# Attention of a language-model layer: another order of TensorE's steps within a turn

**Trace summary.** One profiled execution on the slowest core, in us unless ns is written; L12 is line 12 of the kernel. 1 busy time (PEld: TensorE's weight loads), 2 busy tenths in 40 slices (PEclk: granted clock), 3 DMA queues, 4 the chain that ended last, 5 costly groups with the idle time before them and its releaser, 6 DMA issues. The chain is left out here.

```text
span 4578.3 us, 78805 instructions
## 1 busy us (share of the span) xinstructions
PE 4153.1 (91%) x21924; PEld 2847.3 (62%) x21924; DVE 2922.0 (64%) x6361; ACT 1757.8 (38%) x3345; POOL 1726.6 (38%) x2014
## 2 busy tenths in 40 slices
PE   2998799899989968999999999999988999999999
PEld 1665665566556646666666666666665666666666
DVE  4443422222222227777777777777777999999998
ACT  0222112221222115555555555555554444444444
POOL 5440144443444343333333333333333443444343
PEclk8555899999999989999999999999999999999999
DMA  2221100100010000010000000000001111111111
GB/s 76 62 62 51 28 28 28 37 27 27 27 37 27 23 20 28 28 31 28 29 29 29 30 27 31 27 31 27 31 26 40 46 46 45 45 46 47 45 45 41
DMA packets 190668, 164.74 MB, mean 36 GB/s; under 512 B 36241, under 2 KB 187794, under 8 KB 190610
## 3 DMA queue, kind: packets, MB, share of 16 engines
q1 hardware_dynamic: 181138, 153.83, 10.9%
q0 software_dynamic: 4096, 4.20, 0.5%
q10 hardware_dynamic: 5376, 5.97, 0.4%
HBM read 96.82 MB, written 67.11 MB: 36 GB/s over the span
## 5 line engine op out<-in xcount | busy, mean ns | idle before, releaser
L1347 PE MATMUL ps_gu<-w_gu,ff_xqt 128*128 128x352 f32 x2048 | 641.4, 466 | 0.9 <-ACT ff_xqt L1306 0.9
L1347 PEld LDWEIGHTS ps_gu<-w_gu,ff_xqt 128*128 128x128 f32 x2048 | 380.4, 191 | 203.8 <-issue 3.0
L918 POOL TENSOR_SCALAR_AFFINE_SELECT at_probs<-at_probs 128x2048 f32<-128x2048 f32 x128 | 256.6, 2005 | 625.8 <-ACT at_probs L987 625.8
L762 DVE TENSOR_TENSOR x<-ps_y,xb 128x1024 f32<-128x1024 f32 x32 | 39.2, 1225 | 687.7 <-PE ps_y L722 687.7
L722 PE MATMUL ps_y<-w,hid 128*128 128x256 f32 x2048 | 474.8, 395 | 0.8 <-ACT hid L672 0.8
L1003 PE MATMUL ps_tr<-ident,at_stack 128*128 128x128 f32 x3072 | 433.6, 277 | 35.6 <-ACT at_qt L931 31.9
L705 PE MATMUL ps_h<-x1t,w 128*128 128x512 f32 x1024 | 449.3, 597 | 0.0
L722 PEld LDWEIGHTS ps_y<-w,hid 128*128 128x128 f32 x2048 | 407.7, 201 | 61.2 <-ACT hid L672 1.6
L1003 PEld LDWEIGHTS ps_tr<-ident,at_stack 128*128 128x128 f32 x3072 | 342.9, 141 | 106.2 <-ACT at_qt L931 55.2
L1373 PE MATMUL ps_dn<-w_dn,ff_hqt 128*128 128x256 f32 (+1 forms) x1536 | 379.2, 389 | 1.9 <-ACT ff_hqt L1330 1.9
L1144 DVE TENSOR_REDUCE at_neg_max<-ps_s 128x8 f32<-128x1024 f32 x256 | 313.4, 1224 | 104.8 <-PE ps_s L1060 103.4
(11 more groups left out here) (203 smaller groups left out, 8124.0 us busy)
## 6 DMA issues: line engine op xcount, KB each, us to landing
residual<-emb SPq DMA_DIRECT2D x128, 128.0 KB, 1.7
res_in<-residual SPq DMA_DIRECT2D x32, 512.0 KB, 4.3
mixed<-h_out SPq DMA_DIRECT2D x32, 512.0 KB, 3.2
at_h_in<-mixed SPq DMA_DIRECT2D x128, 128.0 KB, 2.0
at_h_again<-mixed SPq DMA_DIRECT2D x128, 128.0 KB, 2.2
attended<-at_h_new SPq DMA_DIRECT2D x128, 128.0 KB, 2.0
ff_h_in<-attended SPq DMA_DIRECT2D x128, 128.0 KB, 2.0
ff_h_again<-attended SPq DMA_DIRECT2D x128, 128.0 KB, 2.1
```

The source lines that it names most:

```text
L918: nc.gpsimd.affine_select(out=probs[s][:, :, :], in_=probs[s][:, :, :], compare_op=ALU.is_ge, fill=0.0, base=0, pattern=[[0, N_HEAD], [1, ...
L1347: last = nc.tensor.matmul(ps_gu[:, n, 0:HALF], xqt[s][:, k, :], w_gu[:, k, n * HALF:(n + 1) * HALF], start=(k == 0), stop=(k == HALVES - 1))
```

**Starting point.**

| | us |
|---|---|
| time, median of 3 runs | 4580.62 (4579.75 to 4581.84) |
| profiled execution, its own time | 4580.04 |
| profiled execution, span | 4578.3 |
| TensorE (PE) busy | 4153.1 (91%) |
| VectorE (DVE) busy | 2922.0 (64%) |
| ScalarE (ACT) busy | 1757.8 (38%) |
| GpSimd (POOL) busy | 1726.6 (38%) |
| 2000 to 2400 us, within attention: PE busy | 372.05 of 400 |
| the same stretch: DVE, ACT, POOL busy | 310.70, 211.22, 140.52 |

**Task.**

```python
def _L0_attn_ref(x, Wqkv, Wproj):          # x: layer-normed h, (128, 128, 256)
    qkv = x @ Wqkv
    q, k, v = jnp.split(qkv, 3, axis=-1)   # 16 heads of 16
    ...
    Q = _apply_rope(Q, cos, sin)
    K = _apply_rope(K, cos, sin)
    scores = jnp.einsum('bhqd,bhkd->bhqk', Q, K) / math.sqrt(Dh)
    scores = jnp.where(causal, scores, jnp.finfo(scores.dtype).min)
    attn = jax.nn.softmax(scores, axis=-1)
    y = jnp.einsum('bhqk,bhkd->bhqd', attn, V)
    y = y.transpose(0, 2, 1, 3).reshape(B, T, C)
    return y @ Wproj
```

**Change tried.** The order of steps changes on two engines. On TensorE `project_qk` now stands right behind `turn_k`, `turn_y` ahead of `turn_o`, `project_out` behind both, and the first quarter of `values` stands behind `turn_q` and ahead of `turn_qm(0)`; before, it stood behind `project_v`. `TURN` and ScalarE's list follow the new order of y and o.

```diff
-            TURN = {"k": (3, 2), "o": (6, 1), "y": (7, 1), "q": (3, 2), "qm0": (4, 1), "v": (2, 1), "qm1": (4, 1), "x": (1, 1)}
+            TURN = {"k": (3, 2), "y": (7, 1), "o": (6, 1), "q": (3, 2), "qm0": (4, 1), "v": (2, 1), "qm1": (4, 1), "x": (1, 1)}
...
-                run_steps(act, B, [(3, take_k), (6, take_o), (7, take_y), (3, take_q), (4, take_qm(0)), (2, take_v), (4, take_qm(1)),
+                run_steps(act, B, [(3, take_k), (7, take_y), (6, take_o), (3, take_q), (4, take_qm(0)), (2, take_v), (4, take_qm(1)),
                                    (4, exp(0)), (4, exp(1)), (5, take_heads), (1, take_x)], LAG, unroll=4)
...
-                run_steps(pe, B, [(4, scores(0)), (4, scores(1)), (3, turn_k), (6, turn_o), (2, project_qk), (7, turn_y), (7, project_out),
-                                  (3, turn_q), (4, turn_qm(0)), (2, project_v), (5, values(range(0, 4))), (4, turn_qm(1)),
+                run_steps(pe, B, [(4, scores(0)), (4, scores(1)), (3, turn_k), (2, project_qk), (7, turn_y), (6, turn_o), (7, project_out),
+                                  (3, turn_q), (5, values(range(0, 4))), (4, turn_qm(0)), (2, project_v), (4, turn_qm(1)),
                                   (5, values(range(4, 8))), (4, scores_t(0)), (4, scores_t(1)), (5, values(range(8, N_HEAD))), (1, turn_x)], LAG, unroll=4)
```

**Predicted.** The prediction took TensorE to set the attention's pace, idle only at three waits for ScalarE's copies: 0.94 - 0.36 - 0.03 = 0.55 us a turn, times 128 = 70 us, giving 4510 us, range 4475 to 4545 us.

**Effect.** The kernel now needs 2.3% less time.

| | before | after |
|---|---|---|
| median of 4 runs, us | 4581.23 | 4474.1 (4469.27 to 4475.47) |
| ratio to before | | 0.9765, 95% interval 0.9748 to 0.9782 |
| profiled execution, span | 4578.3 | 4472.8 |
| first projection of queries and keys to first gate product | 1699.0 to 3458.1 = 1759.1 | 1699.0 to 3352.9 = 1653.9 |
| one turn, steady state | 13.50 | 12.65 |

The change saves 107 us. In the two profiled executions the spans differ by 105.5 us, and 105.2 us of that lie in the attention; it starts at the same microsecond, and the feed-forward part behind it takes as long as before, within 0.3 us. A turn is 0.85 us shorter (2400.09 to 2413.59 us between the first scores of two turns before, 2409.04 to 2421.69 us after), and 128 times 0.85 is 109 us.

A forecast was written before the change was run, and what follows sets the result against it.

The forecast's parts named there:

- All three waits for ScalarE: TensorE's waits before the stack's transposes, output projection and heads' transposes, 0.24, 0.46 and 0.24 us a turn, were to go.
- the most that this change can give: Attention stage: TensorE's idle time at the three steps, 0.94 us a turn, over 128 turns 120 us, as upper limit.
- about 0.36 us comes back: First row maxima transposes to transposed scores' second half: VectorE's 3.58 us stays, TensorE loses 0.37 us work, new wait 0.36 us.
- The sum: Net gain in the attention: 0.94 - 0.36 - 0.03 = 0.55 us a turn, times 128 = 70 us.
- the 0.03: The term of 0.03 us a turn subtracted in the net; some hundredths of waiting were expected to stay at the projection.
- The quarter of the values might wait for VectorE's addition: Bank shared with the output projection: an addition late by 0.8 us costs 0.25 us a turn, about 4612 us; slower, chance 0.03.

**Why the prediction missed its range by a microsecond.**

The forecast was 4510 us, with a range of 4475 to 4545; measured were 4474.1. The kernel became faster because TensorE waits less for ScalarE's copies at three steps: that gave 1.21 us a turn, and 0.36 us came back behind VectorE. The direction and this mechanism were forecast; the gain was mis-sized, 70 us forecast and 107 measured, because the waits were priced by their idle time.

*All three waits for ScalarE go, but for some hundredths at the projection.* Right by the idle column: TensorE's idle time in front of those steps fell from 0.94 us a turn to a few hundredths. From start to start more is left at the output projection: with the second output's transposes moved ahead of the projection of queries and keys, it is 1.30 us from the heads' transposes over the output projection to the queries' transposes, and 1.59 us in the changed kernel. So a wait of 0.29 us a turn is still there, with 0.02 us of idle time to show for it.

*They are worth their idle time, 0.94 us a turn, 120 us in all, "the most that this change can give".* This is the step that failed, and it is the main cause of the larger gain. From start to start of TensorE's steps the three were worth more: behind the keys' transposes 1.28 us became 0.87, around the two outputs' transposes and the projection 0.49 + 0.85 = 1.34 us became 0.84, and behind the queries' transposes 1.27 us became 0.97. That is 0.41 + 0.50 + 0.30 = 1.21 us a turn, or 155 us before what comes back, and not at most 120 us. The timeline of the last two, before (the step behind the queries' transposes starts at 2408.49 us):

```profile
2405.40 0.38 PE L1003 MATMUL ps_tr<-ident,at_yv 128*128 128x128 f32 x2
2406.25 1.13 PE L1043 MATMUL ps_o<-wproj,at_yt 128*128 128x256 f32 x4 [0.46 <-ACT at_yt L931]
2407.22 1.04 PE L1003 MATMUL ps_tr<-ident,at_stack 128*128 128x128 f32 x8
```

And after:

```profile
2400.82 0.38 PE L1003 MATMUL ps_tr<-ident,at_yv 128*128 128x128 f32 x2
2401.03 0.60 PE L1003 MATMUL ps_tr<-ident,at_yu 128*128 128x128 f32 x4
...
2401.66 1.13 PE L1043 MATMUL ps_o<-wproj,at_yt 128*128 128x256 f32 x4
2402.62 1.04 PE L1003 MATMUL ps_tr<-ident,at_stack 128*128 128x128 f32 x8
2403.59 0.42 PE L1080 MATMUL ps_o<-at_probs,at_v_aug 128*32 128x128 f32 x8
```

A step that needn't wait starts before the recorded end of the one ahead (0.17 us before it, at the keys), and a wait takes this overlap away as well. With the wait, that stretch is counted as busy time of its own; without it, the next step's busy time covers it: TensorE's busy time in a turn fell from 12.56 to 12.28 us, with the same instructions at the same granted clock. The Trainium skill, Perfetto Trace Analysis, section Identifying the Most-Contended Engine, says that the busy share of matmuls is not a good measure of how close a kernel is to roofline, because pipelined instructions look smaller in the trace; these 0.28 us agree with the second half of that.

Putting a wait back behind the keys' transposes alone, by that same move of the second output's transposes, raised that step from 0.87 to 1.28 us again, with 0.24 us shown as idle. The kernel took 4495.6 us, 21.5 us more and not 52, as the hidden wait of 0.29 us a turn at the output projection vanished by it.

*VectorE's copies and casts between the first row maxima and the second half of the transposed scores don't shorten, and about 0.36 us comes back.* Right. That stretch is 3.57 us after and 3.58 us before, and the quarter of the values, now outside it, adds 0.36 us to TensorE's way. With that quarter put back alone the kernel took 4463.7 us, no more than the change as it stands: this third of the change gives nothing. With one of VectorE's casts moved behind its copy of the second row maxima, so that the copy starts 2.30 to 2.36 us after the transposes of the first row maxima and not 2.83 us, the kernel took 4424.4 us, 50 us less.

*The sum.* 1.21 - 0.36 = 0.85 us a turn, times 128 = 109 us; measured 107. The forecast's 0.94 - 0.36 - 0.03 = 0.55 us has the first term too small, by 0.27 us, of which 0.17 us lie at the keys' transposes; what the 0.03 stood for is already inside the 1.21.

*The quarter of the values might wait for VectorE's addition.* In the changed kernel it doesn't: the addition ends 0.34 us before the values start.

**What to carry to other kernels.**

On TensorE, price a wait from the start of one step to the start of the next, against a place where the same step is followed without a wait, rather than from the idle column. Here 0.24 us of idle time stood for 0.41 us, and 0.02 us for 0.29; the weight load's own idle time, 0.26 us there, showed the wait that the matmuls' column hid. Only against a place that itself held a hidden wait did the idle time shown, 0.53 us, match the cost, 0.51 us. And look at which chain of another engine spans the place where work is put: work moved out of that span fills a wait in front and is paid for behind it.

**What was not expected of the hardware.**

VectorE's normalisation of x, 256 values in each partition, takes 610 ns on average in the kernel before and 1154 ns in the changed one, with the same operands. Groups of VectorE in the same stretch, first before and then after:

```profile
L1122 DVE TENSOR_SCALAR at_xn<-at_h_in,at_mv,at_rs 128x256 f32<-128x256 f32 x82 | 50.0, 610 | 0.0
```

```profile
L1122 DVE TENSOR_SCALAR at_xn<-at_h_in,at_mv,at_rs 128x256 f32<-128x256 f32 x87 | 100.4, 1154 | 0.0
```

It now starts early in GpSimd's addition of the rotary products, and ends only behind it. The timeline after, then before:

```profile
2402.91 1.28 POOL L908 TENSOR_TENSOR at_roped<-at_r_cos,at_r_sin 128x512 f32<-128x512 f32 x1 [0.46 <-DVE at_r_sin L1131]
2403.17 1.17 DVE L1122 TENSOR_SCALAR at_xn<-at_h_in,at_mv,at_rs 128x256 f32<-128x256 f32 x1
```

```profile
2407.04 1.27 POOL L908 TENSOR_TENSOR at_roped<-at_r_cos,at_r_sin 128x512 f32<-128x512 f32 x1 [0.81 <-DVE at_r_sin L1131]
...
2407.92 0.54 DVE L1122 TENSOR_SCALAR at_xn<-at_h_in,at_mv,at_rs 128x256 f32<-128x256 f32 x1
```

In both kernels VectorE ends 0.15 us after GpSimd (2404.34 against 2404.19 us, 2408.46 against 2408.31 us). The Trainium skill, GPSIMD Engine Reference, section Key points, says that GpSimd shares its SBUF interfaces with VectorE and contends with some of its instructions; the traces agree in so far as the end of the one follows the end of the other, though no run took GpSimd's addition away. It cost nothing here: VectorE still waited 0.39 us for TensorE at the copy that follows. With one cast moved behind the copy it begins to cost: in one turn the normalisation takes 1.40 us, the copy of the first row maxima starts right behind it at 2406.78 us, and TensorE waits 0.16 us for that copy, a wait that the profile names in 23 of 90 turns. VectorE's 52 us of additional busy time in the whole span (2922.0 to 2974.4 us) are not work that was added.
